# Queries from x's transposed copy, scaled on GpSimd, with a centred Wq, and one subtraction of the maxima

**Profiler page.** One profiled execution on the slowest core, in us unless ns is written; L12 is line 12 of the kernel. 1 busy time (PEld: TensorE's weight loads), 2 busy tenths in 40 slices (PEclk: granted clock), 3 DMA queues, 4 the chain that ended last, 5 costly groups with the idle time before them and its releaser, 6 DMA issues.

```text
span 1221.9 us, 30322 instructions
## 1 busy us (share of the span) xinstructions
PE 1191.9 (98%) x10994; PEld 975.7 (80%) x10995; DVE 652.7 (53%) x1814; ACT 544.7 (45%) x896; POOL 425.5 (35%) x356
## 2 busy tenths in 40 slices
PE   7999999999999999899999999999999999999996
PEld 6677767777777676788888888888888888888995
DVE  3678878888888888744552222222222222222332
ACT  3566656666666665555322222222222222223442
POOL 3211434444444443235555333333333322222332
PEclk9999999999999999999999999999999999999999
DMA  5545556555555443444444433333333333333432
GB/s 157 156 140 142 177 170 175 174 175 176 177 174 179 140 142 102 103 75 89 77 77 77 61 52 52 52 52 52 52 50 50 52 51 50 51 52 40 58 48 32
DMA packets 176432, 121.07 MB, mean 99 GB/s; under 512 B 103840, under 2 KB 159392, under 8 KB 176320
## 3 DMA queue, kind: packets, MB, share of 16 engines
q1 hardware_dynamic: 148832, 81.41, 27.1%
q0 software_dynamic: 26400, 37.09, 17.4%
q10 hardware_dynamic: 1088, 1.05, 0.2%
HBM read 57.24 MB, written 45.46 MB: 84 GB/s over the span
## 4 chain that ended last, share of the span: by engine, by line
PE 93%; DVE 3%; DMA 2%; issue 1%; ACT 0%; SPq 0%; POOL 0%; POOLq 0%; DVEq 0%
PE banks L566 75%; PE banks L595 5%; PE banks L609 5%; PE banks L620 4%; DMA heads<-qT 2%; PE banks L601 1%; DVE row_max L1091 1%; PE banks L572 1%; PE banks L649 1%; DMA out<-x_sb,token 1%; SPq L309 0%; PE banks L750 0%; ACT qT L911 0%; DVE att_rows L1104 0%; DVE q_less L1098 0%
## 5 line engine op out<-in xcount | busy, mean ns | idle before, releaser
L513 POOL DMA_INDIRECT out<-x_sb,token x135 | 210.7, 1561 | 414.7 <-DVE x_sb L1442 348.0
L929 ACT ACTIVATE qT<-banks 128x1024 f32<-128x1024 f32 (+1 forms) x75 | 70.4, 939 | 462.5 <-PE banks L566 462.5
L1436 DVE TENSOR_TENSOR heads<-qT,banks 128x1024 f32<-128x1024 f32 (+1 forms) x75 | 83.6, 1115 | 340.1 <-PE banks L566 340.1
L566 PE MATMUL banks<-down_sb,heads 128*128 x1080 | 245.5, 379 | 0.9 <-DVE heads L1436 0.9
L566 PE MATMUL banks<-xnT,kT 128*128 128x256 f32 (+1 forms) x1216 | 242.8, 357 | 0.6 <-DVE xnT L1321 0.6
L566 PE MATMUL banks<-xnT,probs 128*128 128x256 f32 (+1 forms) x1184 | 238.4, 359 | 0.0
L566 PEld LDWEIGHTS banks<-xnT,kT 128*128 128x128 f32 x1216 | 212.1, 190 | 25.9 <-issue 0.7
L566 PEld LDWEIGHTS banks<-xnT,probs 128*128 128x128 f32 x1184 | 208.4, 190 | 25.1
L566 PEld LDWEIGHTS banks<-down_sb,heads 128*128 128x128 f32 x1080 | 204.0, 190 | 28.2 <-issue 1.1
L462 POOL DMA_INDIRECT sorted_x<-xn,slots_now x128 | 125.3, 979 | 235.7 <-PE banks L620 82.6
L1091 DVE TENSOR_REDUCE row_max<-banks 128x16 f32<-128x2048 f32 x64 | 146.5, 2290 | 25.4 <-PE banks L595 24.9
(11 more groups left out here) (187 smaller groups left out, 1240.8 us busy)
## 6 DMA issues: line engine op xcount, KB each, us to landing
xn<-sorted_x SPq DMA_DIRECT2D x240, 64.0 KB
x_sb<-in_x SPq DMA_DIRECT2D x16, 512.0 KB, 3.9
ctxT_sb<-in_ctx SPq DMA_DIRECT2D x16, 512.0 KB
heads<-kT SPq DMA_DIRECT2D x128, 64.0 KB, 2.4
heads<-qT SPq DMA_DIRECT2D x128, 64.0 KB
xT_sb<-in_xT SPq DMA_DIRECT2D x16, 512.0 KB, 5.3
out<-x SPq DMA_DIRECT2D x16, 512.0 KB, 3.6
gate_sb<-_L_ffn_kernel_gating_EDF SPq DMA_DIRECT2D x8, 512.0 KB
```

The costliest lines, as they stand in the source:

```text
L513: pool.indirect_dma_start(out=out[:, :], out_offset=bass.IndirectOffsetOnAxis(ap=token[:, v, h:h + 1], axis=0), in_=ys[:, 2 * u + h, :], i ...
L566: last = nc.tensor.matmul(dst, lhsT, rhs, start=(i == 0), stop=(i == len(pairs) - 1))
L929: nc.scalar.activation(gatedT[:, 0:w * F], all_banks[:, 1024 * place:1024 * place + w * F], ACT.Silu).then_inc(s_silu, 1)
L1436: nc.vector.tensor_tensor(fusedT[:, u, 0:w * F], gatedT[:, 0:w * F], gate_up[:, 1024:1024 + w * F], ALU.mult).then_inc(s_fuse, 1)
```

**Timings so far.**

- time, median of 3 runs: 1220.46 us (1219.6 to 1222.76)
- the profiled execution, its own time: 1223.66 us, span 1221.9 us
- TensorE busy, share of the span; share of the last chain: 98%; 93%
- VectorE, ScalarE, GpSimd busy: 53%, 45%, 35%
- 300 to 330 us: TensorE, VectorE, ScalarE, GpSimd busy: 29.85, 26.36, 19.69, 12.29 of 30 us
- the same stretch: granted clock: 1.00
- 160 to 460 us: TensorE waiting for the heads' transfer: 3.9 us in 4 waits
- GpSimd add x_bo, 128x1024 f32 (L455): 2.38 us each
- heads from kT, transfer of 64 KB, issue to landing: 2.4 us
- x transposed, transfer of 512 KB: 5.3 us
- ScalarE normalisation of one sequence (L870, xn): 0.60 us
- ScalarE copy of a turned half (L894): 0.59 us

**Reference program.**

```
def _layernorm(x, eps=1e-05):
    m = mean(x); v = var(x)
    return (x - m) / sqrt(v + eps)
Q = layernorm(x) @ Wq + bq          # per head; K, V = ctx @ Wk + bk, ctx @ Wv + bv
attn = softmax(Q @ K.T / sqrt(16))
x = x + (attn @ V) @ Wo + bo
x = x + ffn(layernorm(x))           # router logits, top 2 of 8, silu(x Wg) * (x Wu), Wd
```

**Change tried.** The queries' product reads x from its transposed copy, multiplied on GpSimd by the inverse deviation of each token. That factor is needed along the free axis in all partitions, so it is stored to HBM and read back to all of them. The mean is not subtracted from x; each column of Wq has its mean taken out once, by a product with ones on TensorE and an instruction on VectorE. The router product of x moves one group ahead, from a group's first sequence to the second of the group before, and its swap to the third. The subtraction of the maxima is one instruction over 128x512 in place of two over 128x256, and the second scores wait for the whole of it. The block ends without GpSimd's drain. Group 0 still takes the old way.

```diff
--- before.py
+++ after.py
...
         sorted_x = nc.dram_tensor("sorted_x", (SORTED_ROWS, ROW), fp32, kind="Internal").ap()
+        rstd_rows = nc.dram_tensor("rstd_rows", (GROUPS, TOK * GROUP), fp32, kind="Internal").ap()
...
         xnT = sb("xnT", [P, DC, GROUP * TOK])
+        rstd_rep = xn[:, 2:4].rearrange("p s d -> p (s d)")
         qT, kT = (sb(n, [P, 2, GROUP, DC, TOK]) for n in ("qT", "kT"))
...
         s_xt1, s_xt1c = sem("normed_swapped"), sem("normedT_ready")
+        s_rstd_out, s_rstd_rep, s_scaled = (sem(n) for n in ("rstd_rows_stored", "rstd_repeated", "xT_scaled"))
+        s_wq_sum, s_wq_centred = sem("wq_columns_summed"), sem("wq_centred")
         s_piece, s_piece_c = sem("keys_queries_product"), sem("keys_queries_ready")
...
-        block = ctx.enter_context(nc.Block())
+        block = ctx.enter_context(nc.Block(no_gpsimd_drain=True))
...
                 wait(sp, s_logitT, g)
+                wait(sp, s_scaled, g - 1)
                 sp.dma_start(xT_sb[:], xT[:, bass.ds(g * GROUP * TOK, GROUP * TOK)].rearrange("(c p) t -> p c t", p=P)).then_inc(s_xT, 16)
...
                 spread(i, 1, qT, s_qh)
+
+            def store_rstd(g):
+                sp.wait_ge(s_rstd, g + 1)
+                sp.dma_start(rstd_rows[g].rearrange("(t b) -> t b", b=GROUP), rstd[:],
+                             allow_slow_non_contiguous=True).then_inc(s_rstd_out, 16)
+
+            def repeat_rstd(g):
+                sp.wait_ge(s_rstd_out, g * 16)
+                wait(sp, s_scaled, g - 1)
+                sp.wait_ge(s_xt1, 2)
+                sp.dma_start(rstd_rep, rstd_rows[g].partition_broadcast(P)).then_inc(s_rstd_rep, 16)
...
                     i = g * GROUP + b
+                    nxt = g + 1 < GROUPS
+                    if b == 0 and nxt and g > 0:
+                        store_rstd(g + 1)
+                    if i == 1:
+                        load_xT(1)
                     if 0 < i < SEQS - 1:
...
                         spread_queries(i + 1)
+                    if b == 0 and nxt and g > 0:
+                        repeat_rstd(g + 1)
+                        load_xT(g + 1)
+                    if i == 1:
+                        store_rstd(1)
+                        repeat_rstd(1)
                     if b == 3 and far:
...
                         store_x1(g - 1)
-                    if b == 1 and g + 1 < GROUPS:
-                        load_xT(g + 1)
                     if b == 2 and far:
-                        wait(sp, s_norm, g + 2)
+                        wait(sp, s_ln, (g + 2) * LN_STEPS)
                         wait(sp, s_xbo, g + 2)
...
                 wait_rows(sp, g)
-            sp.wait_ge(s_xt1, GROUPS * 2)
+            sp.wait_ge(s_xt1, 2)
...
             def keep_x(g, u):
-                wait(pool, s_norm, g + 1)
+                if g == 0:
+                    wait(pool, s_norm, 1)
                 if not isinstance(g, int) or g > 1:
...
                                         ALU.add).then_inc(s_xbo, 1)
+
+            def scale_xT(g):
+                pool.wait_ge(s_piece, g * 4)
+                pool.wait_ge(s_xT, (g + 1) * 16)
+                pool.wait_ge(s_rstd_rep, g * 16)
+                nc.gpsimd.tensor_tensor(xnT[:].rearrange("p c (b t) -> p c b t", t=TOK), xT_sb[:].rearrange("p c (b t) -> p c b t", t=TOK),
+                                        rstd_rep.rearrange("p (t b) -> p b t", b=GROUP).unsqueeze(1).broadcast_to([P, DC, GROUP, TOK]),
+                                        ALU.mult).then_inc(s_scaled, 1)
...
                         root2(g - 1)
+                    if b == 1 and nxt:
+                        scale_xT(g + 1)
                     if b == 3 and far:
...
+            def sum_wq(bank):
+                product(bank[:, 0:D], [(ones_f, wq_sb[:, c, :]) for c in range(DC)]).then_inc(s_wq_sum, 1)
+
             def queries(g, m, bank):
-                wait(pe, s_xt1c, g * 2 + 2)
+                wait(pe, s_scaled, g)
+                pe.wait_ge(s_wq_centred, 1)
                 product(bank, [(wq_sb[:, c, m * P:(m + 1) * P], xnT[:, c, :]) for c in range(DC)]).then_inc(s_piece, 1)
...
+                wait(pe, s_less, i + 1)
                 for c in range(4):
-                    if c % 2 == 0:
-                        wait(pe, s_less, i * 2 + c // 2 + 1)
                     for j in range(STRIPS):
...
                         pe.wait_ge(s_xt1c, 2)
-                    if b == 1 and core:
-                        wait(pe, s_logitTc, g + 1)
                     if b == 2 and nxt:
-                        wait(pe, s_xt1c, (g + 1) * 2 + 2)
+                        wait(pe, s_logitTc, g + 2)
+                    if i == 1:
+                        wait(pe, s_logitTc, 1)
+                    if i == 2:
+                        pe.wait_ge(s_wq_centred, 1)
                     if i > 0:
...
                         pe.wait_ge(s_wo_wide, 1)
-                    if b == 2 and core:
-                        wait(pe, s_x_logits, g + 1)
+                    if i == 2:
+                        wait(pe, s_x_logits, 1)
+                    if b == 3 and nxt:
+                        wait(pe, s_x_logits, g + 2)
                     if b == 0 and g >= 3:
...
                         wait(pe, s_table, 1)
-                    if b == 1 and nxt and i != 1:
-                        wait(pe, s_xt1c, (g + 1) * 2 + 1)
                     scores(i)
...
                     swap_max(i, other_bank(i, 3))
-                    if b == 1 and core:
-                        swap_logits(g, other_bank(i, 3)[:, P:2 * P])
+                    if i == 1:
+                        swap_logits(0, other_bank(i, 3)[:, P:2 * P])
+                    if b == 2 and nxt:
+                        swap_logits(g + 1, other_bank(i, 3)[:, P:2 * P])
                     if i == 1:
...
                     if i == 1:
-                        norm_swapped(1, 0, other_bank(i, 0))
-                        wait(pe, s_less, i * 2 + 2)
-                        wait(pe, s_x_logits, 1)
-                        norm_swapped(1, 1, other_bank(i, 3))
-                    if b < 2 and nxt and g > 0:
-                        wait(pe, s_less, i * 2 + 2)
-                        if b == 1:
-                            wait(pe, s_x_logits, g + 1)
-                        norm_swapped(g + 1, b, other_bank(i, 3))
+                        sum_wq(other_bank(i, 0))
                     if i == 0:
                         wo_through_router(other_bank(i, 0))
-                    if b == 0 and core:
+                    if i == 0:
+                        route_logits(0, other_bank(i, 2))
+                    if b == 1 and nxt:
                         wait(pe, s_turn, i)
-                        route_logits(g, other_bank(i, 2))
+                        route_logits(g + 1, other_bank(i, 2))
                     if b == 0 and g == EARLY_GROUPS + 2:
...
                 wait(act, s_logitT, g + 1)
+                wait(act, s_logit, g)
                 nc.scalar.activation(logitsT[:], bank[:, 0:TOK], ACT.Copy).then_inc(s_logitTc, 1)
...
                         gap_exp(g - 2)
-                    if b == 0 and nxt and g > 0:
-                        first_norm(g + 1, (0, 1))
                     if nxt and b == 3:
...
                         copy_values(i + 1, other_bank(i, 1))
-                    if b == 0 and nxt and g > 0:
-                        first_norm(g + 1, (2, 3))
                     if b == 3 and core:
...
                         copy_values(i + 1, other_bank(i, 1))
-                    if i == 1:
-                        copy_normed(1, 0, other_bank(i, 0))
-                        copy_normed(1, 1, other_bank(i, 3))
-                    if b < 2 and nxt and g > 0:
-                        copy_normed(g + 1, b, other_bank(i, 3))
-                    if b == 0 and core:
-                        copy_logitsT(g, other_bank(i, 2))
+                    if i == 0:
+                        copy_logitsT(0, other_bank(i, 2))
+                    if b == 1 and nxt:
+                        copy_logitsT(g + 1, other_bank(i, 2))
                     softmax_exp(i)
-                    if i == 0:
-                        first_norm(1, (0, 1, 2, 3))
...
                 wait(dve, s_scoreT, i)
-                for c in range(0, 4, 2):
-                    nc.vector.tensor_tensor(q_less[:, c:c + 2, :], q_heads[:, i % 2, c:c + 2, :],
-                                            bank[:, 0:TOK].unsqueeze(1).broadcast_to([P, 2, TOK]), ALU.subtract).then_inc(s_less, 1)
+                nc.vector.tensor_tensor(q_less[:], q_heads[:, i % 2], bank[:, 0:TOK].unsqueeze(1).broadcast_to([P, 4, TOK]),
+                                        ALU.subtract).then_inc(s_less, 1)
...
                     one, two = (core if b > 0 else prev), (core if b > 1 else prev)
-                    if b == 0 and core and g > 0 and g < GROUPS - 1:
-                        first_shift(g + 1)
                     if b == 2 and prev:
...
```

(19 more changed lines are left out.)

**Effect.** Run time went up by 1.6%.

| | before | after |
|---|---|---|
| time, median | 1221.24 us (1219.6 to 1222.76, 4 runs) | 1240.56 us (1237.05 to 1243.54, 4 runs) |
| the profiled execution, its span | 1221.9 us | 1235.2 us |

The ratio is 1.0157, 95% interval 1.0126 to 1.0188: the kernel became slower by some 19 us. The two profiled executions differ by 13.3 us only, as the kernel after was profiled in the fastest of its four runs (1237.05 us), and the kernel before in one of 1223.66 us, above its runs in the table.

The account below looks back on a forecast made before the run. TensorE was taken to bound the attention stage. Gains of 3.7 (twelve groups), 2.3 (first three) and 1.8 (drain) less 3.1 of costs gave -4.7 us, 1215.8, put slightly lower at 1214.8; range 1208 to 1219.5.

Parts of the forecast that it names:

- The new GpSimd product is off the path: Attention stage: GpSimd's multiplication of transposed x was to cost no time, having from mid second sequence to late third.
- An add of the same size, 2.38 us: Attention stage: an existing GpSimd add's 2.38 us, taken as the measure of the new multiplication's length.
- VectorE is close behind TensorE: A group's first sequence: VectorE's serial path about 7.25 us against TensorE's 6.68, so TensorE waits about 0.57 us.
- The gain of 0.3 us per group with full routing: Attention stage: 0.88 us of transposes removed less 0.57 of waiting; twelve such groups give 3.7 us.
- The drain as 1.77 us: Kernel's end: removing GpSimd's drain was to save 1.77 us on the last chain.
- The small costs: Attention stage: one wait of about 1 us for the centred Wq; last group's whole-subtraction waits, 4 x 0.3 us.
- the strongest rival: Attention stage: stored, repeated deviations in the heads' queue delay scores 0.6 us per group, 9 us, giving 1224; slower overall 0.06.
- The whole subtraction: Attention's last group: nothing fills the wait for the single subtraction of the maxima, costing 4 x 0.3 us.

**Why the prediction was wrong.**

A gain of 5.7 us was forecast, to 1214.8; the kernel lost 19 us.

- **The new GpSimd product is off the path, because GpSimd is idle enough and its result comes in time: this step failed, and it is the main cause.** The result came in time except for the first product's, for which TensorE waited 1.8 us once. But while the product runs, 2.9 us per group, a VectorE instruction that starts inside it with both inputs in SBUF (the on-chip memory of the tiles) stands still until it ends: the routing's `tied<-rest,second`, 0.19 us before, took 2.36 us and ended 0.05 us behind the product. The last 14 of the 15 products each caught one such instruction. Two of the routing's instructions alone took 31.4 us more of VectorE's time, and TensorE's waits for the row maxima, which VectorE takes after these instructions, rose from 3.4 to 27.6 us. With the product cut to 8 columns the kernel took 1210.2 us instead of 1240.6; with fills of the same tile and length in its place 1214.3. It is the product's reads that cost, not GpSimd's time or its writes.
- The Trainium skill states this in "SBUF — State Buffer", section "Who interferes with whom": a VectorE instruction with two SBUF inputs contends with a GpSimd instruction that reads SBUF, not with one that only writes it. This case's traces agree with both halves: 2.36 us beside the product, 0.19 beside the fills.
- **An add of the same size, 2.38 us, as the measure of the product: near in length (2.9 us), misleading in effect.** In the kernel before, the add of x and the bias on GpSimd reads SBUF too. What made it harmless was its place: in 15 of 16 cases the row maximum, whose input lies in PSUM (where TensorE writes its results), was the only VectorE instruction that it met, and once it met none. From the timeline of the kernel before:

```profile
312.87 2.28 DVE L1091 TENSOR_REDUCE row_max<-banks 128x16 f32<-128x2048 f32 x1
313.12 2.38 POOL L455 TENSOR_TENSOR x_bo<-x_sb,bo_sb 128x1024 f32<-128x1024 f32 x1 [2.12 <-DVE shift L1086]
```

  In the kernel after one add, at 42.72 us, ran beside the attention's multiplication instead, and that took 2.28 us in place of 0.42.
- **VectorE is close behind TensorE: right, and not carried through.** In a group's first sequence TensorE was forecast to wait 0.57 us for the row maximum once the transposes and the router's product have left; with the small product it waited 0.50 us there. The same analysis should have been put to the product: of what makes VectorE 2.2 us later on this path, most reaches TensorE (waits of 1.3 to 2.3 us in the third sequence of most groups).
- **The gain of 0.3 us per group with full routing: mis-sized, it was nothing.** From the add of x and the bias in one group to the next, over eight groups, 30.1 us before (223.02 to 463.83) and 30.2 with the small product (216.02 to 457.69). In these groups TensorE was busy 233.6 us instead of 238.3 and idle 8.1 instead of 2.6. Over 180 to 480 us it waited 4.7 us for the row maxima, where it hadn't waited before, and 4.9 for the heads' transfer, which was 1.8 before. The kernel after has 32.0 us per group.
- **The drain as 1.77 us: mis-sized.** From the start of GpSimd's last transfer to the end of the span were 8.3 us, and 4.3 (4.0 with the small product) without the drain. With the drain put back alone in the kernel with the small product, the traces differ by 4.2 us behind the last row maximum and the medians, from two chips, by 5.4. The chain's last piece ended at 1215.16 us of a span of 1221.9, and the difference was there to be read.
- **The small costs, a wait of 1 us for the centred Wq and 1.2 us in the last group:** with the small product TensorE had no such wait for Wq. The waits for the subtraction of the maxima, all in the last group, rose by 1.6 us, from 1.5 to 3.1.
- **The transfer of the deviations delays the heads by 0.6 us per group: the strongest rival, too small.** Over the first 540 us TensorE waited for the heads' transfer 5.8 us before, 5.7 with the small product and 6.9 in the kernel after, 1.1 us more over the whole stage.
- **The whole subtraction:** with the two parts put back alone the kernel took 1240.6 us, no change.

Without the product's work, so without right queries, the rest of the change is worth 13 us. About 4 are the drain. Some 3 are won in the first groups, where little routing stands against the transposes. Most of the rest is, in the two traces, one place: in the kernel before one group took 33.5 us instead of 29.9, with a wait of 2.1 us for the heads' transfer at 174 us and the granted clock at 0.50 behind it. The kernel with the small product has no such group, but the same kernel with the drain put back has one again (32.1 us, a wait of 2.1 us at 307.6). Whether the change makes such waits rarer is not shown.

**What to carry to other kernels.**

Before work moves to GpSimd, lay its instruction over VectorE's timeline and look at the operands. If it reads SBUF, the first VectorE instruction with two SBUF inputs that starts inside it lasts until it ends, however small. So it must meet reductions or instructions with an input in PSUM. Then ask how much VectorE can be delayed before the bound engine waits. A start that depends on a transfer will fall now on the safe side and now on the other, so the order has to be forced by a wait on VectorE itself. The kernel before does so with its add: released in most groups by the VectorE instruction ahead of the row maximum, it never met a two-input instruction. For the new product that was not run.

**What the runs showed of the hardware beyond this.**

- Not only two-input instructions stand still. With the product ahead of the rows' writes, `var_eps<-x_squares`, a tensor_scalar of 128x4 with one tensor input in SBUF, took 1.92 us in place of 0.13 and ended with GpSimd's product (197.79 and 197.75). The Trainium skill, "SBUF — State Buffer", section "Who interferes with whom", lists tensor_scalar among the instructions that can enter a mode using both ports; this trace shows the standstill, not the mode.
- An output of four elements per partition is enough: length is no protection. The row maximum (input in PSUM), 2.29 us, and the subtraction (one input in PSUM), 0.69 us, kept their lengths beside the product.
- Which instruction is held hangs on nanoseconds. In the kernel after, `rest<-picks,prob` started 0.017 to 0.019 us ahead of the product in seven groups, kept its 0.15 us, and `tied<-rest,second` behind it was held instead. In four groups it started 0.015 to 0.017 us ahead and was itself held, for 2.9 us.
- Between 20 and 520 us the granted clock fell only behind a pause of TensorE, in all eight traces, but not behind every pause. In the kernel before TensorE stood still from 172.0 to 174.2 us, and from 176 to 179 us the clock was 0.50, the lower of its two levels (1.2 GHz); behind a pause of 3.1 us that ended at 226.6 us in the kernel after it stayed at 1.00. The four runs of the kernel after span 6.5 us, from 1237.05 at a clock of 0.997 to 1243.54 at 0.992.
